# Down-projection by quarters of the outputs, with its weights quantised in place and its operands kept in SBUF

### What is the reference?

```python
def weight_quant(w):
    scale = jnp.clip(jnp.mean(jnp.abs(w)), EPS, None)
    q = jnp.clip(jnp.round(w / scale), -1.0, 1.0) * scale
    return _ste(w, q)
def hbitlinear(x, w, bits):
    xq = act_quant(fwht(x), bits)
    wq = weight_quant(w)
    return jnp.einsum('bsd,fd->bsf', xq, wq)
# w_up: (4096, 2048), w_down: (2048, 4096), x: (8192, 2048)
h = hbitlinear(hidden_states, w_up, ACT_BITS)
h = jnp.square(jax.nn.relu(h))
ffn = hbitlinear(h, w_down, ACT_BITS)
x = _layernorm(x + ffn)
```

### What does the change do?

The down weights are laid out in HBM by quarters of 512 outputs, eight chunks to a quarter; the sum over absolute values still reads all of them once. The second read is spread: the nine first chunks are rounded and signed from step 100 on, at every 2.5th step, and the rest during the down-projection, where the fp8 chunks of a quarter go straight into one of two sets of eight SBUF buffers. Nothing of the down weights is parked. The integers of all eight tiles have SBUF buffers (`hq`), and so have the eight output tiles (`ys`). The down-projection loops over the quarters outside and the tiles inside, with one PSUM bank for each; the last two tiles' transpositions come before tiles 4 and 6 of the first quarter. The staging buffers for weights (`wst`) go from four to three, for both matrices. The moments of an output tile are taken over its first 1536 columns and its last 512 separately. The integers of the up-projection's input are laid out by pairs of tiles. Cut to its core (in `tensor_prog`, `vector_prog`, `scalar_prog`, `sync_prog` and `gpsimd_prog`):

```diff
-        "wdn": np.ascontiguousarray(arr("ffn_w_down").T)
-        .reshape(NFCH, 128, D),
+        "wdn": np.ascontiguousarray(
+            arr("ffn_w_down").T.reshape(8, 4, 128, 4, 512)
+            .transpose(3, 0, 2, 1, 4).reshape(NFCH, 128, D)),
...
-        hqst = at(122880, DF, BF16)
-        w8 = [at(131072 + 2048 * i, D, F8) for i in range(2)]
-        w8b = [at(131072 + 2048 * i, D // 2, BF16) for i in range(2)]
...
-        wst = [at(o, D) for o in (155648, 163840, 147456, 184448)]
+        wst = [at(o, D) for o in (155648, 163840, 147456)]
...
-        dn_off = [147456 + 2048 * i for i in range(12)] + \
-            [131072 + 2048 * i for i in range(6)] + \
-            [73728 + 2048 * i for i in range(14)]
-        dns = [at(o, D, F8) for o in dn_off]
-        dnsb = [at(o, D // 2, BF16) for o in dn_off]
-        hql = [at(32768 + 8192 * i, DF, BF16) for i in range(2)]
-        zls = [at(172032 + 8192 * i, D) for i in range(2)]
-        mrow = at(188416, D)
-        dump2 = [at(106496 + 4096 * i, D, BF16) for i in range(2)]
+        hq = [at(o, DF, BF16) for o in (73728, 81920, 122880, 90112, 32768,
+                                        98304, 40960, 49152)]
+        dn_off = [[131072, 133120, 194688, 184448, 186496, 188544, 190592,
+                   192640],
+                  [196736, 180224, 182272, 143360, 145408, 65536, 67584,
+                   69632]]
+        dns = [[at(o, D, F8) for o in d] for d in dn_off]
+        ys = [at(o, D) for o in (172032, 0, 8192, 16384, 24576, 57344,
+                                 106496, 114688)]
+        mrow = at(135168, D)
+        dump2 = [at(135168 + 3072 * i, 1536, BF16) for i in range(2)]
...
-            return s % 2 if s < 32 else s % 4
+            return s % 2 if s < 32 else s % 3
...
-        sum_at = {32 + j * 3 // 2: j for j in range(NFCH)}
-        rnd_at = {88 + j * 5 // 4: j for j in range(NFCH)}
+        sum_at = {32 + 2 * j: j for j in range(NFCH)}
+        rnd_at = {100 + j * 5 // 2: j for j in range(9)}
         sgn_at = {n + 2: j for n, j in rnd_at.items()}
+        def flips_at(n):
+            q, s = n // 32, n % 32
+            out = []
+            if 1 <= q <= 4 and 22 <= s < 26:
+                out.append((2 * (q - 1), s - 22))
+            if 2 <= q <= 5 and s < 4:
+                out.append((2 * (q - 2) + 1, s))
+            return out
...
-            for fc in range(14):
-                if fc < 2:
-                    sp.wait_ge(d_wp[fc].sem, d_wp[fc][30 + fc])
-                d_dn.dma(sp.dma_start(out=dnsb[fc][:, :], in_=wdn_park[fc]),
-                         "lo")
...
+            def own(t):
+                d_xo[t].dma(sp.dma_start(
+                    out=ys[t][:, :], in_=x_own[t * 128:(t + 1) * 128, :]), t)
+
             sp.wait_ge(p_f.sem, p_f["up", NUP - 1])
-            for fc in range(14, 32):
-                (d_dn2 if fc < 24 else d_dn3).dma(sp.dma_start(
-                    out=dnsb[fc][:, :], in_=wdn_park[fc]),
-                    "a" if fc < 24 else "all")
...
             sp.wait_ge(d_bp.sem, d_bp["all"])
             d_m.dma(sp.dma_start(out=mrow[:, :],
                                  in_=bcast_rows(band_park[127:128, :], 128)),
                     "mean")
+            sp.wait_ge(p_f.sem, p_f["h", 7, 7])
+            own(0)
+            sp.wait_ge(v_f.sem, v_f["s2", 7])
+            for t in range(1, 5):
+                own(t)
+            sp.wait_ge(v_f.sem, v_f["q", 7])
+            for t in range(5, NT):
+                own(t)
+            sp.wait_ge(v_y.sem, v_y["m", 6])
+            d_m.dma(sp.dma_start(out=mrow[:, :], in_=band_park), "rows")
             for t in range(NT):
...
                 sp.wait_ge(v_y.sem, v_y["y", t])
...
+                d_y.dma(sp.dma_start(
+                    out=y_out[t * 128:(t + 1) * 128, :], in_=ys[t][:, :]),
+                    "all")
+            sp.wait_ge(d_y.sem, d_y["all"])
...
-            def park(r):
-                m, j = r // 64, r % 32
-                gp.wait_ge(a_w.sem, a_w["sgn", m, j])
-                if m == 0:
-                    d_pk[j % 4].dma(gp.dma_start(out=wup_park[j],
-                                                 in_=upsb[j % 4][:, :]), j)
-                else:
-                    d_wp[j % 2].dma(gp.dma_start(out=wdn_park[j],
-                                                 in_=w8b[j % 2][:, :]), j)
-
             gp.wait_ge(a_x.sem, a_x[NXC - 1])
             for s in range(128):
                 r = before(s)
@@ -517,12 +480,14 @@
                 elif r is not None and r // 32 % 2 == 0:
                     gp.wait_ge(a_w.sem, a_w["abs", r // 64, r % 32])
                 elif r is not None:
-                    park(r)
+                    j = r % 32
+                    gp.wait_ge(a_w.sem, a_w["sgn", r // 64, j])
+                    if r < 64:
+                        d_pk[j % 4].dma(gp.dma_start(
+                            out=wup_park[j], in_=upsb[j % 4][:, :]), j)
                 d_ws[slot(s)].dma(gp.dma_start(
                     out=wst[slot(s)][:, :],
                     in_=(wup_d if s < 64 else wdn_d)[s % 32]), s)
-            for r in range(124, 128):
-                park(r)
...
-                        xq[:, cc * T + q * 256:cc * T + (q + 1) * 256],
+                        xq[:, q * 4096 + cc * 256:q * 4096 + cc * 256 + 256],
...
+            for n in range(NUP + 9):
                 if n < NUP:
                     up_proj(n)
                 for t, g in blocks_at(n):
                     had2(t, g)
...
-                if n == 86:
+                flips(n)
+                if n == 98:
                     wsum_dn()
 
 
-            p = p_y
-            for t in range(NT):
-                b0 = t % 2 * 4
-                for ns in range(4):
-                    claim(b0 + ns)
-                te.wait_ge(d_hl[t % 2].sem, d_hl[t % 2][t])
+            def down(t, q):
+                b = (q * NT + t) % 6
+                claim(b)
+                te.wait_ge(a_f.sem, a_f["hq", t])
                 for fc in range(NFCH):
-                    if t == 0 and fc == 0:
-                        te.wait_ge(d_dn.sem, d_dn["lo"])
-                    if t == 0 and fc == 14:
-                        te.wait_ge(d_dn2.sem, d_dn2["a"])
-                    if t == 0 and fc == 24:
-                        te.wait_ge(d_dn3.sem, d_dn3["all"])
-                    for ns in range(4):
-                        mm = te.matmul(
-                            pb[b0 + ns][:, :],
-                            hql[t % 2][:, fc * 128:(fc + 1) * 128],
-                            dns[fc][:, ns * 512:(ns + 1) * 512],
-                            start=(fc == 0), stop=(fc == NFCH - 1))
-                p.up(mm, ("dn", t))
-                for ns in range(4):
-                    seen_by[b0 + ns] = (v_y, ("z", t))
-                if t < 2:
-                    p = p_f
-                    for k in range(4):
-                        flip2(6 + t, k, 4 * (1 - t) + k)
-                    p = p_y
+                    if t == 0 and fc % 4 == 0:
+                        te.wait_ge(a_w.sem, a_w["sgn", 1, 8 * q + fc // 4])
+                    mm = te.matmul(
+                        pb[b][:, :], hq[t][:, fc * 128:(fc + 1) * 128],
+                        dns[q % 2][fc // 4][:, fc % 4 * 512:
+                                            fc % 4 * 512 + 512],
+                        start=(fc == 0), stop=(fc == NFCH - 1))
+                p_y.up(mm, ("dn", t, q))
+                seen_by[b] = (v_y, ("z", t, q))
+            for q in range(4):
+                for t in range(NT):
+                    if q == 0 and t == 4:
+                        for n in range(150, 154):
+                            flips(n)
+                    if q == 0 and t == 6:
+                        for n in range(160, 164):
+                            flips(n)
+                    down(t, q)
...
+                if n == 96:
                     wsum(1)
-                if n == 87:
+                if n == 99:
                     wscl(1, pb[7])
                 if n in rnd_at:
                     wround(1, rnd_at[n])
+                if n == 144:
+                    wround(1, 9)
+                    wround(1, 10)
+                    wround(1, 11)
+
 
             v = v_y
-            for t in range(NT):
...
+            ve.wait_ge(v_f.sem, v_f.n)
+            v.up(ve.tensor_scalar(o2s[:, :], o2s[:, :], wscale[:, 1:2], None,
+                                  AX.mult))
+            ve.wait_ge(v.sem, v.n)
+            def block(t, q):
+                c = slice(q * 512, (q + 1) * 512)
+                if q == 0:
+                    ve.wait_ge(d_xo[t].sem, d_xo[t][t])
+                ve.wait_ge(p_y.sem, p_y["dn", t, q])
+                v.up(ve.scalar_tensor_tensor(
+                    ys[t][:, c], pb[(q * NT + t) % 6][:, :], o2s[:, t:t + 1],
+                    ys[t][:, c], AX.mult, AX.add), ("z", t, q))
+            def add_rows(t):
```

(209 more changed lines are left out.)

49 lines of the change are left out of this document (removed).

### What did one profiled run look like?

The page is one execution under the profiler, slowest core; times in us unless marked ns, Lnnn a source line. Parts: engine busy times, 40 slices in busy tenths (PEclk is TensorE's granted clock), DMA queues, the critical chain, the costliest instruction groups (busy, mean ns, idle before and its releaser), DMA issues.

```text
span 1471.8 us, 21622 instructions; the slowest of 8 cores (1449.2 to 1471.8 us)
## 1 busy us (share of the span) xinstructions
PE 1014.1 (69%) x7475; PEld 654.1 (44%) x7475; DVE 811.0 (55%) x1112; ACT 793.0 (54%) x1002; POOL 168.2 (11%) x277
## 2 busy tenths in 40 slices
PE   3672555556656699531577599789878738899995
PEld 1222554456555344221445366567645423444442
DVE  0003766558764698683545566667867794423222
ACT  2225897658756567366677578575656530221111
POOL 1111111110000000001244311010212210000000
PEclk9996867757878899765799999999888878999998
DMA  9998999996589899426799989896799968332322
GB/s 285 342 337 247 310 331 307 321 292 196 182 269 332 299 326 317 145 113 230 246 330 334 336 267 323 292 321 226 241 336 320 340 207 285 134 124 115 114 87 85
DMA packets 73291, 376.97 MB, mean 256 GB/s; under 512 B 9040, under 2 KB 9296, under 8 KB 41808
## 3 DMA queue, kind: packets, MB, share of 16 engines
q0 software_dynamic: 35216, 210.52, 42.4%
q1 hardware_dynamic: 37968, 165.08, 34.0%
HBM read 341.48 MB, written 34.60 MB: 256 GB/s over the span
## 4 chain that ended last, share of the span: by engine, by line
DMA 36%; PE 31%; ACT 11%; DVE 11%; issue 9%; SPq 1%; POOL 1%; DVEq 0%; ACTq 0%; POOLq 0%
PE pb L856 15%; DMA mem<-x_far 14%; DMA mem<-wup 6%; PE pb L783 5%; DMA mem<-wup_park 4%; DVE mem L880 4%; DMA mem<-wv 3%; PE pb L798 3%; ACT mem L1559 3%; DMA wdn_park<-mem 3%; PE pb L713 2%; ACT mem L1448 2%; DMA mem<-wdn 2%; ACT mem L1434 2%; DMA mem<-xo_t 2%
## 5 line engine op out<-in xcount | busy, mean ns | idle before, releaser
L570 PE MATMUL pb<-mem 128*128 128x104 bf16 (+3 forms) x992 | 207.9, 256 | 176.5 <-DVE mem L880 167.2
L783 PE MATMUL pb<-mem 128*128 128x256 bf16 x2048 | 256.3, 283 | 59.6 <-ACT mem L1559 32.1
L783 PEld LDWEIGHTS pb<-mem 128*128 128x128 fp8e4 x2048 | 204.7, 102 | 110.8 <-issue 73.5
L856 PE MATMUL pb<-mem 128*128 128x512 fp8e4 x1024 | 227.7, 386 | 28.9 <-DMA mem<-hq_park 23.2
L880 DVE SCALAR_TENSOR_TENSOR mem<-mem 128x2048 bf16<-128x2048 f32 (+2 forms) x82 | 176.6, 2165 | 121.7 <-ACT mem L1448 121.3
L572 PE MATMUL pb<-mem 128*128 128x104 bf16 (+3 forms) x992 | 208.5, 257 | 0.0
L574 PE MATMUL pb<-mem 128*128 128x104 bf16 (+3 forms) x992 | 208.0, 257 | 0.0
L570 PEld LDWEIGHTS pb<-mem 128*128 128x128 bf16 x992 | 118.7, 120 | 194.3 <-issue 187.7
L1434 ACT ACTIVATE mem<-mem 128x1440 f32<-128x1440 f32 x80 | 112.2, 1403 | 119.9 <-DMA mem<-x_far 119.7
L1448 ACT ACTIVATE mem<-mem 128x2048 bf16<-128x2048 f32 (+2 forms) x81 | 145.6, 1801 | 50.6 <-DMA mem<-wv 29.2
L856 PEld LDWEIGHTS pb<-mem 128*128 128x128 bf16 x1024 | 101.5, 99 | 154.4 <-issue 38.1
(11 more groups left out here) (148 smaller groups left out, 1198.5 us busy)
## 6 DMA issues: line engine op xcount, KB each, us to landing
mem<-wup POOLq DMA_DIRECT2D x64, 1024.0 KB, 10.0
mem<-wdn POOLq DMA_DIRECT2D x64, 1024.0 KB, 9.5
mem<-x_far POOLq DMA_DIRECT2D x80, 720.0 KB, 9.0
mem<-wup_park SPq DMA_DIRECT2D x96, 256.0 KB, 7.2
mem<-wq SPq DMA_DIRECT2D x16, 1024.0 KB, 12.1
mem<-wk_t SPq DMA_DIRECT2D x16, 1024.0 KB, 10.3
mem<-wv SPq DMA_DIRECT2D x16, 1024.0 KB, 9.0
mem<-wo SPq DMA_DIRECT2D x16, 1024.0 KB, 7.4
```

What stands on the lines that cost most here:

```text
L570: te.matmul(out, lh, rh, start=first, stop=False, skip_group_check=skip)
L783: mm = te.matmul(pb[b][:, 0:256], ups[n % 4][:, cc * 128:(cc + 1) * 128], xq[:, cc * T + q * 256:cc * T + (q + 1) * 256], start=(cc == 0), ...
L856: mm = te.matmul(pb[b0 + ns][:, :], hql[t % 2][:, fc * 128:(fc + 1) * 128], dns[fc][:, ns * 512:(ns + 1) * 512], start=(fc == 0), stop=(fc ...
```

### What were the times without the change?

| | before |
|---|---|
| device time, median of 3 (lowest to highest) | 1479.86 us (1476.03 to 1480.73) |
| profiled execution: its own time | 1473.32 us |
| profiled execution: span of the slowest core | 1471.8 us |
| spans of the eight cores | 1449.2 to 1471.8 us |
| granted TensorE clock, mean by core | 0.846 to 0.858 of full speed |
| busy: PE / PE weight load / DVE / ACT | 69% / 44% / 55% / 54% |
| bytes moved by DMA, mean rate | 376.97 MB, 256 GB/s |
| down-projection matmuls (L856), x1024 | 227.7 us busy, mean 386 ns |
| up-projection matmuls (L783), x2048 | 256.3 us busy, mean 283 ns |

### Did it help?

Run time went down by 5.5%.

The changed kernel takes 1397.7 us (median of 4, 1393.9 to 1400.9) against 1480.3 us; the ratio is 0.945 with a 95% interval of 0.9414 to 0.9486. In some executions the cores of one die or of both run slower at a lower granted clock, whatever the kernel (one of the four of the kernel before took 1507.9 us), and every ratio here leaves those executions out.

A forecast was written before the change was run, and what follows sets the result against it. It took DMA, ScalarE and VectorE to bound the rounding steps, and TensorE the down-projection after a gap. Gains of 26 + 6 + 4 + 2 + 25, less 8 and 3, make 52 us: 1428 us, range 1400 to 1455.

The forecast's parts named there:

- rounding nine chunks instead of 32: Last 40 up-projection steps, from 88 on: most return from 3.9 to 3.1 us each, 31 us, of which 25 are taken.
- The discount of 6 us: Last 40 up-projection steps: of the 31 us computed for fewer rounded chunks, only 25 were counted as gain.
- the limits as DMA, ScalarE and VectorE: Steps in which the down weights are rounded: they run at the pace of these three rather than of TensorE.
- The wait that the forecast quoted: Up-projection while rounding, kernel before: ScalarE's signs waited 31.5 us for the parking buffers.
- its paces, counted in matmuls per window: Up-projection: 256 matmuls in 50 us are 3.1 us a step, 205 once rounding has begun are 3.9.
- The third staging buffer: First 32 up-projection steps: three staging buffers instead of four, taken as 8 us lost.
- The gap in front of the down-projection: Before the first down matmul: 29 us of reloading shrinks to 3 us for the Hadamard tail, 26 us gained.
- shorter pauses: Down-projection, last two tiles' transpositions: pauses of 4.6 us each become 1.5 us each, 6 us gained.
- a warm start: Down-projection: the first two tiles took 30.6 and 29.5 us, the others 27.9; a warm TensorE saves 4 us.
- The end: After the last matmul: the tail shrinks by about 2 us.
- The fear that chunks would come late in the down-projection: Down-projection: signs hide behind a quarter's 56 us of matmuls; 3 us allowed for chunks waiting for late buffers.
- the way to a slower kernel: Last three quarters each wait 20 us for chunks, three staging buffers cost 50 us: about 1527 us; chance of slower 0.03.

### Why the forecast had the direction right and the gain too small

The main cause of the gain is that 23 of the 32 chunks of the down weights are no longer read, rounded, signed and parked while the up-projection runs, but during the down-projection, which had room for them. With this handling put back alone, parking, reload and sum spacing included, the kernel took 1483.4 us, 0.3% over the kernel before, and the last 40 steps of the up-projection took 182.4 us instead of 120.8. With four staging buffers in both arms, putting it back cost 60 us, 4.0% of the time before, 42.5 of them in these 40 steps.

- The forecast said that rounding nine chunks instead of 32 would bring the last 40 steps from 3.9 us a step back to 3.1, 31 us, of which it took 25. This is the step that failed most. They gained 47.7 us as the mean over the cores: from 4.21 us a step (168.5 / 40) to 3.02 (120.8 / 40). The pace before had been read from one 50 us window of 205 matmuls, and that window was faster than the stretch as a whole: from 1150 to 1190 us there were only 122 matmuls, 5.2 us a step. The discount of 6 us had no row behind it, and little held the steps back once the rounding had gone (TensorE was idle for 9.1 us in them). So the mechanism was right, and the term was about half of what was measured.
- The forecast named the limits as DMA, ScalarE and VectorE without saying how they add. With three staging buffers, rounds, signs and parks without 29 of the loads cost 20.7 us in these steps, loads and parks without the work 18.4 us, and all together 61.6. VectorE's program is in order: where it waits for a chunk to round, the split that the next Hadamard block needs waits behind it, and TensorE behind that. With everything put back VectorE waited 44.1 us for chunks and TensorE 52.5 us for VectorE; with a fourth staging buffer it was 15.1 and 29.9, and the whole cost 42.5 us, near the sum of the two parts. The wait that the forecast quoted, ScalarE's for the parking buffers, does not set the pace by itself: in these steps it was 32.4 us before, and 5.8 with everything put back on three staging buffers, where the steps were slower.
- The forecast did not name the clock in these steps, though its paces, counted in matmuls per window, hold what the clock costs. About 15 of the 45 us that separate the slowest cores in these steps are busy time: nearly the same matmuls took 129.2 us at a mean granted clock of 0.85, in a stretch where TensorE was idle for 38.8 us, and 113.9 us at 0.96 with 9.1 us idle. The Trainium skill says in "TensorE: Matmul & The Clock Gate", under "What's actually happening", that the array runs at half or full rate, 1.2 or 2.4 GHz, by how busy it has been; a mean between 0.5 and 1 is then a mixture of the two. The two stretches agree with this: less idle time, and a higher mean clock.
- Steps 31 to 87 were given no term, and gained 18.6 us. The wider spacing of the sums is 8.0 of them: at the old spacing alone, these steps took 174.3 us against 166.3. What gave the other 10.6 us stays open. Most of the gain shows as one wait: TensorE waited 22.9 us for the reload of the parked up weights in these steps before, 8.5 after, and 16.4 at the old spacing (slowest cores).
- The third staging buffer was to cost 8 us in the first 32 steps. It cost 16.5: with four buffers they took 117.9 us instead of 134.2, and the kernel 1384.4 us. The 8 us had no row behind them: the forecast gave only the pace of 4.0 us a step and the DMA share of 1.00 (333 GB/s). With three buffers it was 297 GB/s at 0.89 (750 to 800 us in both traces), and VectorE waited 69.0 us for chunks instead of 49.8.
- The gap in front of the down-projection was to shrink by 26 us, to 3, since weights and integers need no reload. It shrank from 26.9 to 8.2 as the mean over the cores, 18.7 us. The size was read from the slowest core (29.4), and the Hadamard blocks, the transposition and its ScalarE copy that still stand there take 8 us and not 3.
- In the down-projection the forecast gave 10 us for shorter pauses and a warm start. It was 8.7 (236.0 to 227.3), near the sum by luck, since neither part came as forecast. On the slowest cores the pauses for transpositions went from 4.6 us to 3.3 and 3.2 instead of 1.5, which gives 2.7 us and not 6; the 1024 matmuls went from 227.7 us to 221.0, which gives 6.6 and not 4, at a granted clock of 1.00 throughout, where the first 128 had taken 30.6 us at 0.90. The end gave 1.5 us, near the 2 forecast.
- The fear that chunks would come late in the down-projection, 3 us in the sum and the way to a slower kernel, did not come true: its matmuls waited 0.0 us, though 23 chunks are now rounded and signed beside them; VectorE waited 15.3 us for chunks there, and TensorE did not have to wait for it. Behind the last pause 832 matmuls took 179.59 us, 215.9 ns each. The Trainium skill gives 215.7 ns for back-to-back matmuls of 512 columns at the full clock ("TensorE: Matmul & The Clock Gate", "Wait — 56ns, not 53.3ns?"), and the trace agrees.

The forecast's terms are set here against the means over the cores of the profiled executions, which add up to 77.3 us; the timed medians differ by 82.6, and the 5 us between the two are not assigned to a stage. From the forecast's 52 us to 77.3: +22.7 for the last 40 steps, +18.6 for steps 31 to 87, +3 for chunks that were not late, -8.5 for the buffer, -7.3 for the gap, -1.3 and -0.5 for the down-projection and the end, and -1.4 until step 0, which no part of the change was to touch.

### What carries over to other kernels?

Work that shares an in-order engine with the critical stream can cost more than its busy time when it also waits for transfers. Here it was 61.6 us in 40 steps with three staging buffers and 42.5 with four, for work that cost 20.7 us without its loads. Move such work, loads and all, beside a stage that is bound by another engine and has idle DMA and VectorE time. Size such a move by the steps' own records over the whole stretch and over all cores, with and without the work, and not by one window. Before giving up a staging buffer, ask how much of a buffer's cycle is not transfer (in this kernel a round of 1.3 us and a sign of 2.0 us hold it): here the fourth was worth 16 us in 32 steps, with DMA already at a share of 1.00.

### What did the runs show of the hardware that had not been expected?

- With three staging buffers two burdens on the same 40 steps did not add: 20.7 us for the engine work, 18.4 for the traffic, 61.6 for both. With four buffers both together cost 42.5, close to the sum; there the two were not run one by one.
- A DMA share of 1.00 at 333 GB/s was reached only with the fourth staging buffer of 1 MB. With three the share was 0.89 at 297 GB/s, and the steps were 14% longer (134.2 against 117.7 us).
- The same idle time went with different clocks. Without the loads TensorE was idle for 24.0 us of the last 40 steps (143.0 - 119.0, core 0), mainly in eight waits of up to 4.8 us, and the granted clock was 0.93. With the loads alone it was idle for 24.5 us (141.0 - 116.5, core 5), mainly in 18 waits of up to 2.1 us, and the clock was 0.98. Over the eight cores the clock was 0.92 to 0.96 in the first case and 0.95 to 1.00 in the second. That the length of the waits makes the difference was not tested.
